# Expert places found in four rounds, and sums ahead of the values' products, in an attention and mixture-of-experts block

**Trace summary.** One profiled execution on the slowest core, in us unless ns is written; L12 is line 12 of the kernel. 1 busy time (PEld: TensorE's weight loads), 2 busy tenths in 40 slices (PEclk: granted clock), 3 DMA queues, 4 the chain that ended last, 5 costly groups with the idle time before them and its releaser, 6 DMA issues.

```text
span 486.8 us, 11919 instructions
## 1 busy us (share of the span) xinstructions
PE 401.6 (82%) x4946; PEld 292.8 (60%) x4946; DVE 242.8 (50%) x471; ACT 122.4 (25%) x265; POOL 140.1 (29%) x138
## 2 busy tenths in 40 slices
PE   2818999999999999987859989879999999999000
PEld 0406868787878787866524656456777777776000
DVE  4515676757566675648462758442222222221093
ACT  1101212121303031211104320403333333334140
POOL 9000011110202020202200478711443344334262
PEclk9978999999989998999888999879999999999555
DMA  8983332724241505062100125232232223320482
GB/s 291 304 205 78 106 82 78 239 75 117 71 117 42 147 28 159 24 169 84 66 2 0 55 97 184 86 97 67 81 97 93 87 89 93 104 88 10 149 288 82
DMA packets 53323, 52.72 MB, mean 108 GB/s; under 512 B 22148, under 2 KB 48301, under 8 KB 52662
## 3 DMA queue, kind: packets, MB, share of 16 engines
q1 hardware_dynamic: 41024, 28.94, 21.4%
q0 software_dynamic: 4576, 12.40, 7.9%
q10 hardware_dynamic: 7670, 10.62, 6.4%
HBM read 28.88 MB, written 21.05 MB: 103 GB/s over the span
## 4 chain that ended last, share of the span: by engine, by line
PE 78%; DVE 9%; DMA 4%; issue 3%; SPq 1%; ACT 1%; POOL 0%; POOLq 0%; ACTq 0%; DVEq 0%
PE bank L1204 13%; PE bank L1219 8%; PE bank L1120 8%; PE bank L1039 7%; PE bank L1012 7%; PE bank L974 6%; PE bank L1130 4%; PE bank L1021 3%; PE bank L1056 3%; PE bank L1027 3%; PE bank L991 2%; PE bank L1188 2%; PE bank L1212 2%; PE bank L1004 2%; DMA region<-second_region 2%
## 5 line engine op out<-in xcount | busy, mean ns | idle before, releaser
L449 POOL DMA_INDIRECT yrows<-second_region,sloti x48 | 47.2, 984 | 87.7 <-ACT second_region L594 86.9
L1204 PE MATMUL bank<-region,second_region 128*128 x192 | 68.0, 479 | 0.6 <-DVE second_region L908 0.4
L908 DVE COPY second_region<-bank 128x256 f32<-128x256 f32 x48 | 20.4, 424 | 88.0 <-PE bank L1188 88.0
L1219 PE MATMUL bank<-w,second_region 88*128 x192 | 49.6, 380 | 1.1 <-ACT second_region L589 1.1
L435 POOL DMA_INDIRECT hslots<-hx,posi x32 | 36.6, 1142 | 38.3 <-DVE posi L815 28.9
L1120 PE MATMUL bank<-xT_region,sw 128*128 128x512 f32 (+1 forms) x96 | 45.9, 633 | 0.6 <-DVE second_region L701 0.6
L1204 PEld LDWEIGHTS bank<-region,second_region 128*128 128x128 f32 x192 | 33.8, 196 | 14.4 <-issue 4.6
L1012 PE MATMUL bank<-region,second_region 64*32 64x128 f32 x1024 | 37.4, 277 | 5.8 <-issue 5.8
L409 POOL TENSOR_TENSOR rstd2s<-ve,cft 128x2 f32<-128x2 f32 x8 | 5.5, 692 | 120.6 <-DVE ve L715 120.6
L692 DVE RECIPROCAL second_region<-bank 128x256 f32<-128x256 f32 x16 | 28.1, 1757 | 23.6 <-PE bank L1044 23.6
L1012 PEld LDWEIGHTS bank<-region,second_region 64*32 64x32 f32 x1024 | 26.9, 108 | 15.8 <-issue 15.7
(11 more groups left out here) (142 smaller groups left out, 615.1 us busy)
## 6 DMA issues: line engine op xcount, KB each, us to landing
hslots<-zeros ACTq DMA_DIRECT2D x8, 768.0 KB, 4.1
second_region<-hslots SPq DMA_DIRECT2D x48, 128.0 KB, 2.0
region<-vd SPq DMA_DIRECT2D x32, 128.0 KB, 3.0
region<-yrows SPq DMA_DIRECT2D x16, 256.0 KB, 5.8
modb<-moddram SPq DMA_DIRECT2D x8, 384.0 KB, 4.1
w<-w2T POOLq DMA_DIRECT2D x4, 704.0 KB, 16.0
region<-second_region SPq DMA_DIRECT2D x64, 32.0 KB, 1.9
vd<-second_region SPq DMA_DIRECT2D x8, 256.0 KB, 2.3
```

What stands on the lines that cost most here:

```text
L449: gp.indirect_dma_start(yrows, bass.IndirectOffsetOnAxis(ap=sloti[:, s:s + 1], axis=0), yo[:, s % RING, :], None, bounds_check=TOPK * T - ...
L908: dve.tensor_copy(rT[:, s % 2].rearrange("p c t -> p (c t)"), RTP).then_inc(rT_s, 1)
L1204: last = pe.matmul(UP(s), rT[:, s % 2, c, :], w13[:, c, bass.ds(experts[s], 1), :], start=c == 0, stop=c == C - 1)
L1219: last = pe.matmul(YP(s), hT2[0:IH, s % 2, k, :], w2[:, k, bass.ds(experts[s], 1), :], start=k == 0, stop=k == 1)
```

**Timings so far.**

| | before |
|---|---|
| median of three runs | 482.7 us (482.07 to 486.93) |
| profiled execution, its own time | 488.65 us |
| its span in the profile | 486.8 us |
| mean granted TensorE clock | 0.926 |
| PE busy | 401.6 us (82%) |
| DVE busy | 242.8 us (50%) |
| POOL busy | 140.1 us (29%) |
| ACT busy | 122.4 us (25%) |

**Task.**

```python
# x: 8 batches x 256 tokens x 256; 16 experts of width 176, two for each token; shared expert of width 352
h = _layernorm(x) * (1 + ca) + sa
x = x + ga * attention(h)            # 32 heads of 8, each query sees a window of 16 keys
h = _layernorm(x) * (1 + cb) + sb
scores = sigmoid(h @ gate_w.T)       # [2048, 16]
topv, topi = top_k(scores, 2)
topv = topv / topv.sum(-1)
y = mlp(h, sw1, sw2, sw3)            # mlp: (silu(h w1') * (h w3')) w2'
for e in range(16):
    y = y + mlp(h, w1[e], w2[e], w3[e]) * weight_of(e, topi, topv)
out = x + gb * y
```

**Modification.**

- Two batches make a round. In iterations 3, 5 and 7 of the attention VectorE picks the experts for the round's four token tiles (`choose`), TensorE counts them (`count`), VectorE adds the ranks to the running total `have` (`ranked`) and finds the rows (`placed`). The fourth round stands in the shared expert. Each round appends tiles to those of the rounds before it, so an expert's tiles are no longer all side by side, and the owner of a tile is found from the tile bounds of all four rounds (`owners`, four times).
- GpSimd scatters four token tiles' rows in each iteration from 3 to 7, and the last 12 behind.
- `hslots` is zeroed by three transfers in iterations 0 to 2 instead of eight.
- The tiles are 47 instead of 48.
- In `times_v` the products that give the softmax sums come first and have a semaphore of their own (`sm_p`); the sums lie in another PSUM bank than before.

The core of the diff:

```diff
-NS = T * TOPK // P + E
+
+NS = (T * TOPK + E * (P - 1)) // P
...
-EARLY = TT - U
+RB = 2
+RT = RB * U
+ROUNDS = B // RB
+
+ZEROED = 3
...
-        SM = [bank[2][:, u * 512 + D:u * 512 + 2 * D].rearrange("p (c t) -> p c t", c=C) for u in range(U)]
+
+        SM = [SP[u][:, 0:D].rearrange("p (c t) -> p c t", c=C) for u in range(U)]
...
-        ranks = bank[2][:, 0:(TT + 1) * E]
-        sitting = bank[2][:, 512:512 + 2 * NS]
+        ranks = bank[2][:, 768:768 + (RT + 1) * E]
+        sitting = bank[2][:, 0:2 * NS]
...
+            def place_rows(i):
+
+                r, q = divmod(i, TOPK * RT)
+                k, t = divmod(q, RT)
+                if i == 0:
+                    gp.wait_ge(row_z, 16 * ZEROED)
+                wait(gp, pos_s, r + 1)
+                at = posi[:, 0, k * TT + r * RT + t:k * TT + r * RT + t + 1]
+                gp.indirect_dma_start(hslots, bass.IndirectOffsetOnAxis(ap=at, axis=0),
+                                      hx[:, r * RT + t, :], None).then_inc(row_w, 16)
+
             def main(it, first, after):
+                i = (it - 3) * TOPK * U
                 if not first:
                     modulated(it - 1)
+                if i >= 0:
+                    place_rows(i)
                 if after > 1:
                     rstd1(it + 2)
+                if i >= 0:
+                    place_rows(i + 1)
+                    place_rows(i + 2)
                 rstd2(it)
+                if i >= 0:
+                    place_rows(i + 3)
 
             rstd1(0)
             rstd1(1)
             over(main)
             modulated(B - 1)
-
-            def place_rows(k, t):
-
-                gp.indirect_dma_start(hslots, bass.IndirectOffsetOnAxis(ap=posi[:, 0, k * TT + t:k * TT + t + 1], axis=0),
-                                      hx[:, t, :], None).then_inc(row_w, 16)
-
-            gp.wait_ge(row_z, 16 * B)
-            for k in range(TOPK):
-                gp.wait_ge(pos_s, k + 1)
-                for t in range(TT):
-                    place_rows(k, t)
+            for i in range((B - 3) * TOPK * U, B * TOPK * U):
+                place_rows(i)
...
-                if it == 0:
-                    act.wait_ge(pads, 7)
-                slots = slice(it * (NS // B), (it + 1) * (NS // B))
-                act.dma_start(hslots_t[:, slots], zeros[:, :].unsqueeze(1).to_broadcast([P, NS // B, D])).then_inc(row_z, 16)
+                if it < ZEROED:
+                    if it == 0:
+                        act.wait_ge(pads, 6)
+                    a, z = it * NS // ZEROED, (it + 1) * NS // ZEROED
...
             def over_sum(it, u):
                 n = U * it + u
-                wait(dve, z_p, n + 1)
+                wait(dve, sm_p, n + 1)
                 dve.reciprocal(rsum[:, u], SM[u]).then_inc(z_r, 1)
                 wait(dve, z_r, n + 1)
+                wait(dve, z_p, n + 1)
                 wait(dve, pr_p, n - U + 1)
                 dve.tensor_tensor(OT[:, u], ZP[u], rsum[:, u], ALU.mult).then_inc(o_s, 1)
 
...
+            def pick(k, a, z):
+
+                n = [P, z - a, E]
+                revb = rev.unsqueeze(1).to_broadcast(n)
+                link(dve.tensor_reduce(top[:, k, a:z], score[:, a:z], AX.X, ALU.max))
+                link(dve.tensor_tensor(cand[:, :, :], score[:, a:z], top[:, k, a:z].unsqueeze(2).to_broadcast(n),
+                                       ALU.is_equal))
+                link(dve.tensor_tensor(cand[:, :, :], cand[:, :, :], revb, ALU.mult))
+                link(dve.tensor_reduce(rtop[:, k, a:z], cand[:, :, :], AX.X, ALU.max))
+                link(dve.tensor_tensor(oh[:, k, a:z], rtop[:, k, a:z].unsqueeze(2).to_broadcast(n), revb, ALU.is_equal))
+                if k == 0:
+                    link(dve.scalar_tensor_tensor(score[:, a:z], oh[:, 0, a:z], -2.0, score[:, a:z], ALU.mult, ALU.add))
+
...
+            def choose(r):
+                a, z = r * RT, (r + 1) * RT
+                dve.wait_ge(lg_s, RB * (r + 1))
+                link(dve.tensor_scalar(score[:, a:z], score[:, a:z], 1.0, None, ALU.add))
+                link(dve.reciprocal(score[:, a:z], score[:, a:z]))
+                for k in range(TOPK):
+                    pick(k, a, z)
+                dve.tensor_tensor(ohb[:, a:z, :], oh[:, 0, a:z], oh[:, 1, a:z], ALU.add).then_inc(ohb_s, 1)
+
+            def ranked(r):
+
+                if r == 0:
+                    dve.wait_ge(pads, 6)
+                dve.wait_ge(rank_p, r + 1)
+                link(dve.tensor_tensor(rank[:, :, :], ranks[:, 0:RT * E].rearrange("p (t e) -> p t e", e=E),
+                                       have[:, :].unsqueeze(1).to_broadcast([P, RT, E]), ALU.add))
+                dve.tensor_tensor(have[:, :], have[:, :], ranks[:, RT * E:(RT + 1) * E], ALU.add).then_inc(rank_s, 1)
+                dve.wait_ge(rank_s, r + 1)
+
+            def placed(r):
+
+                a, z = r * RT, (r + 1) * RT
+                n = [P, RT, E]
+                new, shift, diff, keep, last_shift = (apart[:, q] for q in range(5))
+                link(dve.tensor_scalar(cnti[:, :], have[:, :], float(P - 1), None, ALU.add))
+                link(dve.tensor_scalar(cnti[:, :], cnti[:, :], P.bit_length() - 1, None, ALU.arith_shift_right))
+                link(dve.tensor_copy(tiles_of[:, r + 1], cnti[:, :]))
+                link(dve.tensor_tensor(new, tiles_of[:, r + 1], tiles_of[:, r], ALU.subtract))
+                link(dve.tensor_tensor_scan(behind[:, r + 1], one, new, behind[:, r, E - 1:E], ALU.mult, ALU.add))
+                link(dve.tensor_tensor(shift, behind[:, r + 1], tiles_of[:, r + 1], ALU.subtract))
+                link(dve.tensor_tensor(diff, last_shift, shift, ALU.subtract))
+                link(dve.scalar_tensor_tensor(near[:, :, :], rank[:, :, :], 1.0 / P,
+                                              tiles_of[:, r].unsqueeze(1).to_broadcast(n), ALU.mult, ALU.is_lt))
+                link(dve.tensor_tensor(near[:, :, :], near[:, :, :], diff.unsqueeze(1).to_broadcast(n), ALU.mult))
+                link(dve.tensor_tensor(near[:, :, :], near[:, :, :], shift.unsqueeze(1).to_broadcast(n), ALU.add))
+                link(dve.scalar_tensor_tensor(near[:, :, :], near[:, :, :], float(P), rank[:, :, :], ALU.mult, ALU.add))
+                link(dve.tensor_tensor(oh[:, :, a:z], oh[:, :, a:z],
+                                       near[:, :, :].unsqueeze(1).to_broadcast([P, TOPK, RT, E]), ALU.mult))
+                pos_r = pos[:, :].rearrange("p (k t) -> p k t", k=TOPK)[:, :, a:z]
+                link(dve.tensor_reduce(pos_r, oh[:, :, a:z], AX.X, ALU.add))
+                dve.tensor_copy(posi[:, 0].rearrange("p (k t) -> p k t", k=TOPK)[:, :, a:z], pos_r).then_inc(pos_s, 1)
+                link(dve.scalar_tensor_tensor(keep, new, 0.0, diff, ALU.is_gt, ALU.mult))
+                link(dve.tensor_tensor(last_shift, last_shift, keep, ALU.subtract))
...
                 less_maximum(it, 0)
                 by_window(it, 1)
+                r = round_at(it)
                 if not first:
                     ln2_apply(it - 1)
+                if r is not None:
+                    choose(r)
                 less_maximum(it, 1)
                 if after > 1:
                     ln1_stats(it + 2)
+                if r is not None:
+                    ranked(r)
                 over_sum(it, 0)
+                if r is not None:
+                    placed(r)
                 if after > 1:
                     ln1_apply(it + 2)
                 residual(it, 0)
...
-            def owners():
+            def owners(r):
+
                 link(dve.tensor_tensor(owner[:, :, :], tileno.unsqueeze(2).to_broadcast([P, NS, E]),
-                                       cnt[:, 1].unsqueeze(1).to_broadcast([P, NS, E]), ALU.is_ge))
-                link(dve.tensor_reduce(slot[:, 0], owner[:, :, :], AX.X, ALU.add))
-                dve.tensor_scalar(expert[:, 1:NS + 1], slot[:, 0], float(E - 1), None, ALU.min).then_inc(exp_s, 1)
+                                       behind[:, r + 1].unsqueeze(1).to_broadcast([P, NS, E]), ALU.is_ge))
+                link(dve.tensor_reduce(slot[:, 2 + r % 2], owner[:, :, :], AX.X, ALU.add))
+                if r > 0:
+                    link(dve.tensor_tensor(slot[:, 2 + r % 2], slot[:, 2], slot[:, 3], ALU.add))
+
+            def owned():
+                link(dve.tensor_copy(expert[:, 1:NS + 1], slot[:, 2 + (ROUNDS - 1) % 2]))
+                dve.tensor_scalar(expert[:, 1:NS + 1], expert[:, 1:NS + 1], E - 1, None, ALU.bitwise_and).then_inc(exp_s, 1)
 
             def lanes():
-                dve.wait_ge(pos_s, TOPK)
+                dve.wait_ge(pos_s, ROUNDS)
...
             dve.wait_ge(ld_gb, 16)
             times_b(0)
-            dve.wait_ge(lg_s, B - 1)
-            chances(0, EARLY)
-            pick(0, 0, EARLY)
             times_b(1)
-            pick(1, 0, EARLY)
-            chosen(0, EARLY)
             times_b(2)
-            dve.wait_ge(lg_s, B)
```

(114 more changed lines are left out.)

6 lines of the change are left out of this document (1 added, 5 removed).

**Predicted.** TensorE was taken to bound the attention and shared expert, so its idle time counts: 4.6 + 6 + 3.5 - 9.6 - 2.5 = 2.0 us slower, giving 484.5 us, range 476 to 491 us.

**Outcome.** Change in run time: +2.7%.

The changed kernel takes 498.43 us (median of ten runs, 494.54 to 505.57) against 484.93 us for the kernel before beside it: 1.027 times the time, with a 95% interval of 1.022 to 1.032. That is some 13 us slower. Both profiled executions lie over their medians, the one of the kernel before (488.65 us) by 3.7 us and the one of the changed kernel (503.23 us) by 4.8 us, so stages are read from the traces and the cost of a part from the timed runs.

The account below looks back on a forecast made before the run.

Parts of the forecast that it names:

- the early picks' idle time: Shared expert: TensorE's 5.60 us idle during the first ranking of 14 early token tiles goes, with slower products 9.6 us in all.
- finding the owners: Two VectorE passes of 0.95 us, now four times, find the tiles' owners: 2.5 us for the last, 1 us for the others.
- the tile one-hots: TensorE already waits for these; the last finding of tile owners stands ahead of them and adds 2.5 us.
- one tile less: Expert tiles: one in 48 goes, at 237 products in 50 us and twelve a tile, saving 2.5 us.
- The way in which the time was to end on the other side: Attention: the rounds fit into VectorE's idle time in the two middle iterations, and the time is 477 us.
- the 6 us for these rounds: Attention, the two rounds before the last iteration: 3 us each for TensorE's delayed scores and GpSimd's scatter ahead of the power.
- zeroing in three iterations: Attention: zeroing now lies in three iterations, priced at nothing.
- a round costs 3 us in iterations 3 and 5: Attention: TensorE's next scores wait for a residual behind the placing, and a scatter precedes VectorE's power; 3 us each.
- The 4.6 us for iteration 7: Attention's last iteration: choosing delays the values' products and placing delays the second half, counted as 4.6 us.
- The picking: Choosing experts on VectorE, about 14 chained operations a round, taken as 3.4 us; in the last iteration it delays the values' products.
- GpSimd's scatter ahead of the power: Attention, the two middle rounds: GpSimd's scatter delays the power VectorE needs; priced with the residual's wait at 3 us each.
- the sums hide the reciprocal: Attention: sums ahead of the values' products hide most of the reciprocal; counted into the next figure, without a size of its own.

**Why the prediction was wrong.**

The forecast was 484.5 us, in a range of 476 to 491 us; the time was 498.43 us, 1.027 times that of the kernel before.

The main cause of the slowdown is the three rounds of picking and placing in the attention. Each puts 8 us of short chained VectorE operations into an iteration that TensorE had filled. TensorE waits 15.8 us for VectorE in iterations 3 to 7, where the same attention without rounds (the kernel before with this zeroing and the sums first) waits 2.7 us and the kernel before 4.4 us. These iterations took 138.1 us, against 118.4 us without rounds and 122.4 us in the kernel before. Of the 19.7 us, 13.1 us are the new waits and 6.8 us are TensorE's longer busy time at a lower clock. Some 6 us come back in the shared expert and behind it. By timed runs the rounds are a net loss of 1.7% (8 us), so their own cost is some 14 us, an estimate from the 8 us and the 6.3 us that the traces show coming back.

The second cause costs as much as the rounds do net: zeroing `hslots` in three transfers of 2 MB in place of eight of 0.75 MB, put alone into the kernel before, made it 1.9% slower (interval 0.9 to 3.0%), 9.4 us. Adding the sums ahead of the values' products took about 0.9% back. The three steps were measured as a chain, so 1.9 less 0.9 plus 1.7 makes the 2.7% of the whole by construction; the intervals of the first two overlap, and their split is loose.

- That the early picks' idle time would go from the shared expert was right, and its size nearly: I took 9.6 us out and added 3.5 us for finding the owners, 6.1 us net. The shared expert became 6.6 us shorter than in the kernel before, and 4.2 us shorter than with the same zeroing and sums and no rounds (78.4 against 85.0 and 82.6 us). TensorE's wait for the early picks, 5.60 us, is gone, and its wait for the tile one-hots grew from 1.97 to 4.45 us, the 2.5 us that was forecast.
- That one tile less gives 2.5 us was right within what the traces can tell (3.0 us from the first tile to the end, 2.1 us against the kernel with zeroing and sums).
- The way in which the time was to end on the other side, at 477 us, was that the middle rounds fit into VectorE's idle time. They did not. The figure was also a little low: without the 6 us for these rounds the forecast is 478.7 us, as 2.0 us on 482.7 us make 484.7 us and not 484.5 us.
- That zeroing in three iterations costs nothing was wrong, and is one of the two steps that failed. It was a term put at nothing without a reason: the bytes stay the same, but they share the DMA engines with other transfers in those iterations. Putting the three transfers alone into the kernel before took it from 483.1 to 493.43 us (medians). A stall of TensorE in the middle of a group of products went from 0.86 to 2.90 us, as a packet of its instructions started at 63.6 us in place of 61.4 us, beside the zeroing. That is 2 us of the 9.4 us that the ratio gives. With the zeroing in 12 smaller transfers the packet came on time and the kernel took 498.61 us all the same, so how the rest is lost stays open.
- That a round costs 3 us in iterations 3 and 5 was too low, and is the other step. They grew by 5.8 and 5.4 us against the attention without rounds, and iteration 7 by 6.6 us, where I said 4.6 us: 17.8 us instead of 10.6 us, and 19.7 us with iterations 4 and 6. I had the amount of VectorE's work (8 us a round, measured 8.0 us). The 4.6 us for iteration 7 stood without a working that leads to it. For iterations 3 and 5 I priced only the residual behind the placing and the scatter (waits of 0.66 and 2.48 us), as if they would hide the picking, and they do not: TensorE waits 1.69 and 2.13 us for it there, and 4.64 us in iteration 7. The picking was also longer, 5.2 us where I had 3.4 us; 1.1 us of this is one product that took 1.31 us in place of 0.22 us beside GpSimd's addition. And I left the clock out: it fell from 1.00 to 0.91, 0.94 and 0.93 in the iterations with a round.
- That GpSimd's scatter ahead of the power delays VectorE was right as a wait (2.56 and 1.84 us) and worth nothing in time. With the power computed ahead of the scatter the kernel took 499.84 us, with all scatters moved behind the attention 498.51 us, against 498.43 us.
- That the sums hide the reciprocal was right in sign. I did not give it a term of its own; with the same zeroing, the kernel with the sums first was 0.9% under the one without, and TensorE's waits for the scaled values in iterations 3 to 7 fell from 2.7 to 1.0 us.

That VectorE's chain is what costs in a round is read from the waits and from the scatters being cleared; no run shortened the chain alone. Why waits that are taken away give no time back is only partly shown. In all four variants of the changed kernel (power ahead of the scatter, rows found later as well, scatters behind the attention, zeroing in 12 transfers) the attention's last iteration ran at a clock of 0.75 to 0.86, against 0.93 in the changed kernel's profiled execution, and took 25.3 to 26.8 us against 24.3 us. In timed executions of one kernel a longer time came with a lower clock: the kernel before took 481.24 us at a mean clock of 0.936 and 485.74 us at 0.926. What brings the clock down is open. Behind the first stall it fell to 0.50 in the changed kernel (stall of 3.23 us) and stayed at 1.00 in the kernel with the power ahead of the scatter (stall of 3.16 us).

**What to carry to other kernels.**

Work that fills an idle engine is not free when the engine that bounds the stage waits on its chain: before moving it, count the idle time between two deadlines of that engine in one iteration, not the share over the stage. Price transfers by what shares the DMA engines with them, the instruction fetch of the busiest engine included. And when one removed wait gives nothing back, time the kernel rather than trust one trace: two traces here (spans of 498.4 and 494.6 us against 501.4 us) promised 3 us and more that the timed medians (499.84 and 498.61 us against 498.43 us) did not have.

**What the runs showed of the hardware.**

- A short VectorE operation with two inputs in SBUF waited for a running GpSimd operation. `cand = cand * rev`, 128x64, took 1.31 us beside GpSimd's 128x512 addition (1.27 us) and 0.22 us without it, in each of the three rounds (1.31, 1.31 and 1.30 us). The reduction behind it, with one input, started after and took its 0.22 us. The Trainium skill ("SBUF — State Buffer", Who interferes with whom) has it that a VectorE instruction with two SBUF inputs contends with a GpSimd instruction that reads SBUF; the trace agrees.
- A late packet of instructions stops TensorE in the middle of a group of products, with no semaphore in it. In all eight kernels traced the break in iteration 0 comes after product 21 of 32, and TensorE goes on 2.2 to 2.3 us after a 16 KB packet on the instruction queue starts. In the kernel before (0.75 MB of zeroing, over at 60.3 us) the packet starts at 61.4 us and the stall is 0.86 us. In the six kernels with the 2 MB transfer, the packet starts 0.6 to 1.0 us after the break and the stalls are 2.90 to 3.31 us. With four transfers of 0.5 MB it starts at 61.2 us; the stall is 1.55 us because TensorE reaches the break 0.8 us sooner than in the kernel before. The share of the DMA engines alone does not order them: 0.93, 0.99 (the changed kernel) and 0.62 from 60 to 66 us.
